# Reordering SyncE's loads around expert dispatch and combination

## What was changed

1. The host lays each expert's gate and up weights side by side, in the order in which they stand in SBUF, so that one DMA loads both.
2. The 32 copies of zero blocks move behind the last weight load in SyncE's queue.
3. In the combination the residual X and the shared rows no longer all precede the partial rows or signal with them: VectorE waits for partial rows alone. Layer 1's weights come in three parts, one before each of the load pairs 4, 6 and 8, with a semaphore per part, and each consumer waits for its part where it first needs it.

```diff
 def load_expert(sp, i, e, raw, raw_in):
-    halves = raw[:, 0:KT * 2 * F_EXP].rearrange("p (k n) -> p k n", k=KT)
-    sp.dma_start(halves[:, :, 0:F_EXP], i["L0_ffn_wg"][e].rearrange("(k p) f -> p k f", p=P)).then_inc(raw_in, 16)
-    sp.dma_start(halves[:, :, F_EXP:], i["L0_ffn_wu"][e].rearrange("(k p) f -> p k f", p=P)).then_inc(raw_in, 16)
+    sp.dma_start(raw[:, 0:KT * 2 * F_EXP], i["L0_ffn_wg_wu"][e]).then_inc(raw_in, 16)
     sp.dma_start(raw[0:F_EXP, KT * 2 * F_EXP:], i["L0_ffn_wd"][e]).then_inc(raw_in, 16)
...
                 load_expert(sp, i, e, raw_of(e), raw_in[e % RAW])
-                if e >= EXPERTS - 8:
-                    if e == EXPERTS - 8:
-                        route.pad_sync_wait(sp)
-                    first = 4 * (e - EXPERTS + 8)
-                    rows[:] = values(nc, mybir.EngineType.SP, c.padding[0:1, first:first + 4], EXPERTS * REGION - P)
-                    for row in rows:
-                        sp.dma_start(c.xs_dram[bass.ds(row, P), :], c.xs_dram[EXPERTS * REGION:, :]).then_inc(padded, 16)
...
+            route.pad_sync_wait(sp)
+            for first in range(0, EXPERTS, 4):
+                for row in values(nc, mybir.EngineType.SP, c.padding[0:1, first:first + 4], EXPERTS * REGION - P):
+                    sp.dma_start(c.xs_dram[bass.ds(row, P), :], c.xs_dram[EXPERTS * REGION:, :]).then_inc(padded, 16)
             sp.wait_ge(padded, 16 * EXPERTS)
...
     def sync(sp):
-        for ch in range(4):
-            sp.dma_start(c.X[:, 4 * ch:4 * ch + 4, :], c.x_dram[4 * ch:4 * ch + 4].rearrange("t p d -> p t d")).then_inc(x_back, 16)
-
         def load(t):
             if t >= RING:
                 sp.wait_ge(added, t - RING + 1)
             sp.dma_start(parts_in[:, t % RING, :, :].rearrange("p j d -> p (j d)"),
                          c.yt_dram[TOP * P * t:TOP * P * (t + 1), :].rearrange("(p j) d -> p (j d)", j=TOP)).then_inc(gathered[t % RING], 16)
-            sp.dma_start(shared[:, t % RING, :], c.shared_dram[t]).then_inc(gathered[t % RING], 16)
+            if t % 4 == 1:
+                ch = t // 4
+                sp.dma_start(c.X[:, 4 * ch:4 * ch + 4, :], c.x_dram[4 * ch:4 * ch + 4].rearrange("t p d -> p t d")).then_inc(shared_back[0], 16)
+            if t % 2 == 1:
+                for u in (t - 1, t):
+                    sp.dma_start(shared[:, u % RING, :], c.shared_dram[u]).then_inc(shared_back[t // 2 % 2], 16)
 
         for t in range(RING):
             load(t)
-        weights.sync(sp)
         for t in range(RING, NT):
+            if t % 2 == 0 and t < RING + 6:
+                weights.sync(sp, (t - RING) // 2)
             load(t)
...
     def gpsimd(pool):
         def add_shared(s):
-            if s == 0:
-                pool.wait_ge(x_back, 64)
+            pool.wait_ge(shared_back[s % 2], (32 if s % 2 else 48) * (s // 2 + 1))
             for t in (2 * s, 2 * s + 1):
-                pool.wait_ge(gathered[t % RING], 32 * (t // RING + 1))
                 nc.gpsimd.tensor_tensor(c.X[:, t, :], shared[:, t % RING, :], c.X[:, t, :], ALU.add).then_inc(x_step, 1)
...
             for t in (2 * s, 2 * s + 1):
-                dve.wait_ge(gathered[t % RING], 32 * (t // RING + 1))
+                dve.wait_ge(gathered[t % RING], 16 * (t // RING + 1))
...
+        chosen, done = ((loads[0:4], w.squares_in), (loads[4:6] + loads[8:10], w.up_in), (loads[6:8], w.down_in))[part]
+        for t, n in chosen:
+            sp.dma_start(t[:, :, :], rows(n)).then_inc(done, 16)
```

More of the change, by code:

```diff
@@ L1013, in _ @@
             sp.wait_ge(clear, 1)
-            rows = []
             for e in range(EARLY, EXPERTS):
@@ L1084, in high @@
                 if e < EARLY:
-                    act.wait_ge(early_in, 48 * EARLY)
+                    act.wait_ge(early_in, 32 * EARLY)
                 else:
-                    act.wait_ge(raw_in[e % RAW], 48 * ((e - EARLY) // RAW + 1))
+                    act.wait_ge(raw_in[e % RAW], 32 * ((e - EARLY) // RAW + 1))
                 nc.scalar.copy(W[:, e, 0:SLICE], raw_of(e)).then_inc(w_high, 1)
@@ L1357, in combine_parts @@
     summed = sb("summed_parts", [P, 2, D])
-    gathered = [sem(f"gathered{n}") for n in range(RING)]
-    x_back, x_step, part_sum, added = sem("x_back"), sem("x_step"), sem("part_sum"), sem("parts_added")
+    gathered, shared_back = [sem(f"gathered{n}") for n in range(RING)], [sem(f"rows_back{n}") for n in range(2)]
+    x_step, part_sum, added = sem("x_step"), sem("part_sum"), sem("parts_added")
     parts = Core()
@@ L1373, in load @@
                          c.yt_dram[TOP * P * t:TOP * P * (t + 1), :].rearrange("(p j) d -> p (j d)", j=TOP)).then_inc(gathered[t % RING], 16)
-            sp.dma_start(shared[:, t % RING, :], c.shared_dram[t]).then_inc(gathered[t % RING], 16)
+            if t % 4 == 1:
[4 more added lines that the diff above has]
+                    sp.dma_start(shared[:, u % RING, :], c.shared_dram[u]).then_inc(shared_back[t // 2 % 2], 16)
         for t in range(RING):
             load(t)
-        weights.sync(sp)
         for t in range(RING, NT):
+            if t % 2 == 0 and t < RING + 6:
+                weights.sync(sp, (t - RING) // 2)
             load(t)
-        sp.dma_start(c.CT[:, :, :, :].rearrange("p i k w -> p i (k w)"), c.ct_dram).then_inc(x_back, 16)
-        sp.wait_ge(x_back, 80)
+        sp.dma_start(c.CT[:, :, :, :].rearrange("p i k w -> p i (k w)"), c.ct_dram).then_inc(weights.down_in, 16)
+        sp.wait_ge(weights.down_in, 16 * 6)
     def gpsimd(pool):
         def add_shared(s):
-            if s == 0:
-                pool.wait_ge(x_back, 64)
+            pool.wait_ge(shared_back[s % 2], (32 if s % 2 else 48) * (s // 2 + 1))
             for t in (2 * s, 2 * s + 1):
-                pool.wait_ge(gathered[t % RING], 32 * (t // RING + 1))
                 nc.gpsimd.tensor_tensor(c.X[:, t, :], shared[:, t % RING, :], c.X[:, t, :], ALU.add).then_inc(x_step, 1)
@@ L1431, in raw_weights, with load @@
     w.bg, w.b_up, w.b_down = sb("bg", [P, KT]), sb("b_up", [P, HT]), sb("b_down", [P, KT])
-    w.loaded, w.LOADS = sem("layer1_loaded"), 13
-    def load(sp):
+    w.squares_in, w.up_in, w.down_in = sem("squares_in"), sem("up_in"), sem("down_in")
+    def load(sp, part):
         rows = lambda n: i["L1_" + n].rearrange("(a p) d -> p a d", p=P)
-        for t, n in ((w.square["Wq"], "xattn_Wq"), (w.square["Wg"], "xattn_Wg"), (w.square["Wo"], "xattn_Wo"), (w.kv, "xattn_Wkv"),
-                     (w.up_q, "ffn_w_up_q"), (w.up_scale, "ffn_w_up_scale"), (w.down_q, "ffn_w_down_q"),
[L1438 to L1442, removed]
+        if part == 2:
+            with nc.allow_non_contiguous_dma(reason="one bias per partition"):
+                for t, n in ((w.bg, "xattn_bg"), (w.b_up, "ffn_b_up"), (w.b_down, "ffn_b_down")):
+                    sp.dma_start(t[:, :], i["L1_" + n].rearrange("(a p) -> p a", p=P)).then_inc(w.down_in, 16)
+        loads = ((w.square["Wq"], "xattn_Wq"), (w.square["Wg"], "xattn_Wg"), (w.square["Wo"], "xattn_Wo"), (w.kv, "xattn_Wkv"),
+                     (w.up_q, "ffn_w_up_q"), (w.up_scale, "ffn_w_up_scale"), (w.down_q, "ffn_w_down_q"),
+                     (w.down_scale, "ffn_w_down_scale"), (w.up_a, "ffn_w_up_lora_a"), (w.down_a, "ffn_w_down_lora_a"))
+        chosen, done = ((loads[0:4], w.squares_in), (loads[4:6] + loads[8:10], w.up_in), (loads[6:8], w.down_in))[part]
+        for t, n in chosen:
+            sp.dma_start(t[:, :, :], rows(n)).then_inc(done, 16)
     w.load = load
@@ L1457, in prepare_weights @@
     up_b, down_b = sb("up_b", [RANK, HID]), sb("down_b", [RANK, D])
-    factors_in = sem("factors_in")
     dequant, lora_turned, lora_ready = sem("dequant"), sem("lora_turned"), sem("lora_ready")
@@ L1463, in prepare_weights, with sync @@
     parts = Core()
[L1465 to L1468, removed]
-    def scalar(act):
[L1471 to L1478, removed]
-        def high(n):
+    def sync(sp, part):
+        w.load(sp, part)
+        if part == 1:
+            for t, n in ((up_b, "up"), (down_b, "down")):
+                sp.dma_start(t[:, :], i[f"L1_ffn_w_{n}_lora_b"]).then_inc(w.up_in, 16)
+    def scalar(act):
+        def high(n):
+            if n == 5:
+                act.wait_ge(lora_turned, 1)
+                nc.scalar.copy(up_at[:, :], c.ps[0:RANK, 0, 0:D]).then_inc(lora_ready, 1)
+                nc.scalar.copy(down_at[:, :], c.ps[0:RANK, 1:3, :].rearrange("p b n -> p (b n)")).then_inc(lora_ready, 1)
+            if n == BANKS - 1:
+                act.wait_ge(w.down_in, 16 * 5)
+                nc.scalar.mul(c.half_bg[:, :], w.bg[:, :], 0.5)
+                nc.scalar.mul(c.gated_b_down[:, :], w.b_down[:, :], c.gate[:, 3:4])
+                nc.scalar.copy(c.b_up[:, :], w.b_up[:, :])
             act.wait_ge(bank_ready, n + 1)
@@ L1489, in low @@
         def low(n):
[L1490 to L1496, removed]
+            if n == 3 or n == 7:
```

(29 more changed lines are left out.)

## What the kernel has to compute

```python
x = x + tanh(g_xattn[0]) * L0_xattn(layernorm(x), ctx, ctx)
x = x + tanh(g_ffn[0]) * L0_ffn(layernorm(x), ...)
x = x + tanh(g_xattn[1]) * L1_xattn(layernorm(x), ctx, ...)
x = x + tanh(g_ffn[1]) * L1_ffn(layernorm(x), ...)

def L0_ffn(x):
    scores = sigmoid(x @ gate_w)
    topk_w, topk_i = top_k(scores, 6)
    topk_w = topk_w / (sum(topk_w) + 1e-20)
    combine = sum(one_hot(topk_i, 32) * topk_w[..., None], axis=1)
    g = einsum('td,edf->tef', x, wg)          # wg, wu: 32 x 256 x 96
    u = einsum('td,edf->tef', x, wu)
    routed = einsum('tef,efd,te->td', silu(g) * u, wd, combine)
    shared = silu(x @ sg) * (x @ su) @ sd
    return routed + shared
```

## Where the time went without the edit

| what | value |
|---|---|
| median of 3 runs | 848.53 us (846.28 to 864.9) |
| the profiled execution's own time | 851.46 us |
| its span | 849.7 us |
| PE, DVE, ACT, POOL busy | 78%, 62%, 48%, 41% |
| DMA packets, bytes | 98796, 106.69 MB |
| packets under 512 B | 33717 |

### One profiled run, no edit

How to read it: one execution, slowest core, us unless ns; L and a number is a source line. 1 busy time by engine, 2 the same in 40 slices (tenths; PEclk the granted TensorE clock), 3 DMA queues, 4 the chain that set the end, 5 groups by cost and what they waited for, 6 DMA issues and landing times. The chain is left out here.

```text
span 849.7 us, 16190 instructions
## 1 busy us (share of the span) xinstructions
PE 661.6 (78%) x4569; PEld 463.4 (55%) x4569; DVE 528.5 (62%) x1350; ACT 409.1 (48%) x795; POOL 349.0 (41%) x434
## 2 busy tenths in 40 slices
PE   1699999993457446799999998027948899599997
PEld 0232333321234224799999997014637687377775
DVE  4468888885975110576676665169966477754442
ACT  2489999962444223455555554012244454442221
POOL 4665654463777710176766676212210322110000
PEclk9989999955577659799999999556559899789999
DMA  6133555451577861565666551596700000000001
GB/s 199 59 104 95 164 140 149 136 202 66 159 221 231 258 180 49 150 187 174 181 181 186 176 178 31 220 299 252 281 9 1 1 1 0 0 1 26 25 7 43
DMA packets 98796, 106.69 MB, mean 126 GB/s; under 512 B 33717, under 2 KB 87050, under 8 KB 98080
## 3 DMA queue, kind: packets, MB, share of 16 engines
q1 hardware_dynamic: 85376, 77.82, 31.0%
q0 software_dynamic: 10752, 25.84, 8.3%
q10 hardware_dynamic: 2592, 2.10, 0.7%
HBM read 67.17 MB, written 47.13 MB: 135 GB/s over the span
## 5 line engine op out<-in xcount | busy, mean ns | idle before, releaser
L1201 POOL DMA_INDIRECT yt_dram<-XS,target x128 | 126.2, 986 | 108.6 <-DVE target L1341 55.1
L451 ACT ACTIVATE probs<-ps 128x1024 f32<-128x1024 f32 x128 | 122.8, 1032 | 9.9 <-PE ps L394 9.9
L761 POOL DMA_INDIRECT xs_dram<-XS,slots x96 | 97.8, 1018 | 44.6 <-issue 28.1
L409 PE MATMUL ps<-probs,vals 128*32 128x256 f32 x1024 | 89.2, 425 | 1.9 <-DVE part L517 1.9
L660 PE MATMUL ps<-big,xl 128*128 x256 | 70.9, 277 | 0.0
L659 PE MATMUL ps<-big,xh 128*128 x256 | 70.8, 277 | 0.0
L658 PE MATMUL ps<-big,xh 128*128 x256 | 69.9, 273 | 0.0
L1057 PE MATMUL ps<-shared_w,xt 128*128 128x384 f32 x64 | 37.2, 723 | 39.0 <-ACT xt L1094 39.0
L1297 DVE TENSOR_TENSOR xl<-ps,xh 128x512 fp32r<-128x512 f32 x64 | 44.3, 692 | 32.5 <-ACT xh L1267 32.5
L394 PE MATMUL ps<-q,k 32*128 32x256 f16 x512 | 52.8, 287 | 5.9 <-ACT probs L451 5.3
L1400 DVE TENSOR_REDUCE summed_parts<-parts_in 128x256 f32<-128x1536 f32 x16 | 43.5, 2756 | 20.1 <-DMA shared_in<-shared_dram 20.1
(11 more groups left out here) (276 smaller groups left out, 1796.2 us busy)
## 6 DMA issues: line engine op xcount, KB each, us to landing
XS<-xs_dram SPq DMA_DIRECT2D x128, 134.5 KB
parts_in<-yt_dram SPq DMA_DIRECT2D x16, 768.0 KB, 5.6
xs_dram<-xs_dram SPq DMA_DIRECT2D x32, 134.5 KB, 3.2
split_dram<-split SPq DMA_DIRECT2D x16, 256.0 KB, 2.3
k<-split_dram SPq DMA_DIRECT2D x64, 64.0 KB, 2.3
q<-split_dram SPq DMA_DIRECT2D x64, 64.0 KB, 2.3
raw<-L_ffn_wg SPq DMA_DIRECT2D x24, 96.0 KB, 2.8
raw<-L_ffn_wu SPq DMA_DIRECT2D x24, 96.0 KB, 2.7
```

Source lines behind the costliest of these rows:

```text
L409: mm = nc.tensor.matmul(mix(r)[32 * j:32 * j + 32, mine // 2, :], vals[:, r4, k, mine, j, :], probs[:, w - k + j // 2, j % 2, k, :], start ...
L451: nc.scalar.activation(probs[:, w, :, :, :], scores(w % 2), ACT.Exp, scale=ALPHA).then_inc(exped, 1)
L761: nc.gpsimd.indirect_dma_start(out=c.xs_dram, out_offset=bass.IndirectOffsetOnAxis(ap=slots[:, t, j:j + 1], axis=0), in_=c.XS[:, t, :], in ...
L1201: nc.gpsimd.indirect_dma_start(out=c.yt_dram, out_offset=bass.IndirectOffsetOnAxis(ap=target[:, s // 2 % META, s % 2 * 2 + n:s % 2 * 2 + n ...
```

## On the chip

Change in run time: -3.1%.

| | before | after |
|---|---|---|
| median of 10 runs each | 846.38 us | 821.93 us |
| the profiled execution's own time | 851.46 us | 824.52 us |
| its span | 849.7 us | 822.5 us |

The ratio is 0.9692, with a 95% interval of 0.9672 to 0.9713: 3.1% faster, about 26 us of 847.

A forecast was written before the change was run, and what follows sets the result against it. Each of two stages, dispatch and combination, was taken to be closed by its slowest queue: 848.5 us less 16 us in dispatch and 5 us in the combination gives 827.5, predicted as 828 us, range 818 to 840.

The forecast's parts named there:

- the later steps of the combination: Combination: the same bytes on nearly full queues give back part of about 6 us from an earlier start; 5 us remain.
- the new tail: End of dispatch: eight groups of zero-block copies, about 4.5 us each, take about 35 us, ending near 319 us.
- The landing: End of dispatch: the zero-block copies, issued until near 319 us, have landed near 323 us.
- a little help: Dispatch: two loads per expert in place of three help the last seven experts' earlier issue a little; no separate size.
- the 26 by which the last loads move: Dispatch: the last seven experts are issued by about 284 us instead of 310; only 16 us counted as gain.
- the slow side: Dispatch copies beside the scatters take 7 us a group, not 4.5, adding 20 us; combination gains nothing; about 852 us.

## Afterwards

### Why the prediction was right

The main cause of the measured outcome is the order in SyncE's queue. In the kernel before, each of the last seven expert loads stood behind four zero-block copies, 6.05 us apart, and ScalarE waited 39.6 us for weights, 28.7 of them in that stretch. With the copies moved behind all loads and nothing else changed, the kernel took 830.0 us against 847.5, and the dispatch stage 113.2 us against 128.3. With the copies behind the loads and, in addition, copies of a twentieth of the bytes in the old places, the loads were 5.6 us apart again, ScalarE waited 37.6 us again and the stage took 136.6 us. So it is the time of the issues and address reads in the queue that cost, not the bytes.

Point by point:

- The total was forecast at 827.5 us, from 848.5 us less 16 us in dispatch and 5 us in the combination. Measured: 821.9 us, against 846.4 before. The two causes of the gain (expert loads no longer held behind the copies, an earlier first sum) were right and both sizes a little low; that the later steps of the combination would give time back was not borne out.
- The last seven experts' loads were forecast 2.6 us apart, the last at about 284 us: they came 2.53 us apart, the last at 279.2 us. Of this difference 3.6 us are attention's earlier end.
- The copies were forecast as the new tail, about 35 us, issued until 319 and landed near 323 us. They took 33.6 us and were issued until 315.5 us, which is 319.1 with attention's 3.6 us added back. The shared expert's last store was issued 6 us before the last copy, so the copies set the stage's end, as forecast.
- Dispatch was forecast shorter by 16 us: it was 18.0 us. The landing was the part mis-sized: the last copy had landed 2.1 us after the issues ended, not 4. The prediction's own 323 us would also leave 17.4 us of the 340.4; it took 16 without a price for the step from landing to next stage, which measured 1.2 us. The two loads per expert in place of three, counted as "a little help", were worth 2.7 us when changed alone (125.6 us against 128.3) and 3.0 us on top of the moved copies (110.2 against 113.2); the moved copies alone gave 15.0.
- The 28.7 us of waits in the copies' stretch did not all become gain, since the block of copies is the new limit of the stage. The prediction took this into account when it counted 16 us and not the 26 by which the last loads move.
- The first sum of the combination was forecast about 6 us earlier: it came 6.2 us earlier. Later steps, with a shorter second wait but the same bytes, were to give part of it back so that 5 us remain: none was given back, as from the first sum to the end of the stage both kernels took 86.0 us. The weights' single wait of 6.61 us went; four smaller ones of 5.46 us in total came, and 1.0 us more in the additions behind the last of them. With the partial rows first but the weights still loaded at once, that wait grew to 8.12 us and the stage took 93.2 us instead of 90.8, so loading the weights in parts kept the early start rather than adding to it. The premise that the same bytes cross nearly full queues held: in the 30 us from the stage's first load the DMA engines were busy for 95% and 93% of the time and moved 313 GB/s before and 319 after.
- Longer weight packets in attention were counted as nothing: no effect is seen. Attention ended 3.6 us earlier in the trace after, but in the four traces of kernels that left attention untouched it ended at 205.3, 206.4, 207.1 and 208.2 us as well, against 212.2 in the trace of before. TensorE's granted clock from 150 to 205 us was 0.73 of full speed in the trace before and 0.82 in the one after (0.79 to 0.89 in the four), a mix of its levels 1.2 and 2.4 GHz. No run ties these 3.6 us to the change; without them the two spans would differ by 23.6 us, not 27.2.
- For the slow side the prediction named groups of 7 us beside the scatters. They did not come: 4.2 us each.

The parts add up within the noise. By medians the moved copies, the joined loads and the combination save 16.4, 4.7 and 5.9 us alone, 27.0 in sum, against 24.5 together; by ratios 2.1%, 0.4% and 0.9%, 3.4% in sum, against 3.1%. In the traces the two changes in dispatch save 15.0 and 2.7 us alone and 18.0 together, and the combination 6.4 us alone and 6.2 in the whole.

The Trainium skill, page "DMA: Bandwidth & Descriptors", section "Rules for kernel authors", says that spreading DMAs over several issuing engines brings no bandwidth and only saves sequencer issue time. The run with small copies agrees that time in the issuing queue can be what binds: 5.62 us from one group of copies to the next with hardly any bytes in them. No run here moved copies to another engine's queue.

The same page of the Trainium skill, section "Specifications", wants at least 512 bytes per transfer for the line rate. With the change of layout alone, packets below that fell from 33,717 to 16,821 and the dispatch stage was 2.7 us shorter; the runs do not separate the longer packets from the issue that was saved.

### What to carry to other kernels

Count an in-order DMA queue as an engine: here each issue and each address read took its time there, nearly whatever the bytes. What another engine waits for should stand ahead of what only the barrier needs. Before moving work behind it, add up the block that then stands alone, since it can become the stage's end, as it did here. When one wait for many loads is split, look where each piece lands: here the later waits shrank only from 6.61 to 5.46 us in sum, and the gain was in keeping an earlier start. When two traces are compared stage by stage, see first whether a stage that was not changed moved: attention ended 4.0 to 6.9 us earlier than in the trace of before in kernels that left it as it was.

### What the runs showed of the hardware

- A DRAM-to-DRAM copy of 128 rows took SyncE's queue 0.6 us to issue with rows of 52 bytes (2.42 to 2.54 us for four) and 0.66 to 0.76 us with rows of 1,076 bytes (2.65 to 3.03 us for four): the size hardly mattered.
- In front of four copies at addresses from memory the queue was empty for 1.7 us on average in the kernel before (1.55 to 1.99 us) and for 1.5 us in the run with small copies (1.38 to 1.75 us).
- From the last issue of a zero-block copy to its landing SyncE's queue waited 3.4 us before and 2.1 us after.
- While the first partial rows and weights load, the DMA engines moved 319 GB/s at a busy share of 0.93 (517 to 547 us after). The old order had 313 GB/s at 0.95 in the same part of the stage (538.8 to 568.8 us before): the new order changed what landed first, not the rate.
